# First-layer matmuls of a four-layer 1-D convolution tower on half the array's rows, four per clip in a row, with row stores and pads reordered

### What is the reference?

```python
def _cnorm(x, g, b):                      # over the 128 channels
    m = jnp.mean(x, axis=1, keepdims=True)
    v = jnp.var(x, axis=1, keepdims=True, ddof=1)
    return (x - m) * rsqrt(v + EPS) * g + b
h = relu(_cnorm(_conv(x, conv0_w, conv0_b, 5, 3), n0_w, n0_b))   # x (64,1,10240) -> (64,128,2048), 10 taps
h = relu(_cnorm(_conv(h, conv1_w, conv1_b, 4, 2), n1_w, n1_b))   # -> (64,128,512), 8 taps
h = relu(_cnorm(_conv(h, conv2_w, conv2_b, 2, 1), n2_w, n2_b))   # -> (64,128,256), 4 taps
h = relu(_cnorm(_conv(h, conv3_w, conv3_b, 2, 1), n3_w, n3_b))   # -> (64,128,128), 4 taps
...   # then an MLP for token importance, weighted pooling to 64 tokens, attention, experts
```

### What was edited?

The first layer's rows lie in `R` twice 33 rows deep, the first half of a clip's phases from partition 0 and the second half from partition 64, with the weights `W0` copied to partition 64. Each of a clip's four matmuls contracts 64 rows, lower and upper half in turn (`CONV0_ORDER`), and all four stand after the 10th matmul of `conv1` (after the 4th of `conv3` for the first clip of a step). A clip's load is four DMAs in place of two, and the store of a row is cut into pieces of 128 elements in place of 256. `rows(1)` goes ahead of `wides(0, 3)`; the load of the first clip of a set goes behind the pads; one `turn` per step goes from the 14th to the 22nd matmul, one `quad` from the 6th to the 8th; the reciprocals (`between`) go ahead of `low0`.

```diff
@@ -410,7 +410,7 @@
     ah_done, al_done, a_pads = s.ah_done, s.al_done, s.a_pads
     raw1, raw2 = raw_weights(sb["raw"])
     W2, z_gelu = second_weights(R), s.z_gelu
-    scratch = nc.dram_tensor("scratch", (2 * NTAP, B * T0), F32, kind="Internal").ap()
+    scratch = nc.dram_tensor("scratch", (NTAP, 2 * 2, B * T0 // 2), F32, kind="Internal").ap()
     roots_of = nc.dram_tensor("roots", (2 * GS, T1), F32, kind="Internal").ap()
     P0, V = bank[0:2] + bank[5:7], bank[4]
 
...
@@ -474,8 +474,9 @@
         def store(m):
             group, k = divmod(m, NTAP)
             sp.wait_ge(low_ready, m + 1)
-            rows = scratch[k:2 * NTAP:NTAP, group * SET * T0:(group + 1) * SET * T0]
-            sp.dma_start(rows.rearrange("i (p t) -> p i t", p=P), row_slot(m).bitcast(F32)).then_inc(row_out(m), 16)
+            rows = scratch[k, :, group * SET * T0 // 2:(group + 1) * SET * T0 // 2]
+            src = row_slot(m).bitcast(F32).rearrange("p i (h t) -> p (i h) t", h=2)
+            sp.dma_start(rows.rearrange("s (p t) -> p s t", p=P), src).then_inc(row_out(m), 16)
 
         def roots_stored(g):
             sp.wait_ge(rs_done, g)
...
@@ -513,8 +514,8 @@
             rows(0)
             if has(g, "batch"):
                 roots_stored(g)
+            rows(1)
             wides(0, 3)
-            rows(1)
             if g % SET_GROUPS == SET_GROUPS - 1 and set_at(g) + 1 < NSETS:
                 load_x(set_at(g) + 1)
             rows(2)
...
@@ -545,23 +546,29 @@
             if clip % SET == 0:
                 rows_stored(pool, clip // SET)
             if clip >= RSLOTS:
-                pool.wait_ge(conv0_done, 4 * (clip - RSLOTS) + 4)
-            src = scratch[:, clip * T0:(clip + 1) * T0]
-            pool.dma_start(R[0:2 * NTAP, slot, :], src).then_inc(r_in[slot], 16)
-            pool.dma_start(R[2 * NTAP:TAPROWS, slot, :], src[0:NTAP, :]).then_inc(r_in[slot], 16)
+                for h in range(2):
+                    pool.wait_ge(conv0_done[h], 2 * (clip - RSLOTS) + 2)
+            for h in range(2):
+                src = scratch.rearrange("k (i h) n -> (k i) h n", h=2)[:, h, clip * T0 // 2:(clip + 1) * T0 // 2]
+                at = h * (P // 2)
+                pool.dma_start(R[at:at + 2 * NTAP, slot, 0:T0 // 2], src).then_inc(r_in[slot], 16)
+                pool.dma_start(R[at + 2 * NTAP:at + TAPROWS, slot, 0:T0 // 2], src[0:2 * NTAP:2, :]).then_inc(r_in[slot], 16)
 
         for clip in range(RSLOTS):
             load(clip)
 
         def borders0(clip, slot):
 
-            if clip + RSLOTS < B:
+            first = (clip + RSLOTS) % SET == 0
+            if clip + RSLOTS < B and not first:
                 load(clip + RSLOTS)
             waits_behind(pool, x_in, 16, (h0_low, clip * 4 + 4), (conv1_done, clip - 1))
             t = A0[:, slot]
             for (r, c), (r1, c1) in (((2, 0), (2, 1)), ((3, 0), (1, 1)), ((0, T1 + 1), (2, T1)), ((1, T1 + 1), (1, T1))):
                 nc.gpsimd.tensor_copy(t[:, :, r, c:c + 1], t[:, :, r1, c1:c1 + 1].bitcast(F32))\
                     .then_inc(h0_pads, 1)
+            if clip + RSLOTS < B and first:
+                load(clip + RSLOTS)
 
         def borders(g, n, tile):
             level, s = tile
...
@@ -596,7 +603,8 @@
     def scalar(act, ahead_steps):
         last = TAPROWS
         for dst, src in ((cols[:, :], a["cols"]), (ident[:, :], a["ident"]),
-                         (w0[0:last + 1], a["w0"][0:last + 1]), (w0[last + 1:RROWS], a["w0"][last:last + 1]),
+                         (w0[0:2 * NTAP:2], a["w0"][0:NTAP]), (w0[1:2 * NTAP:2], a["w0"][NTAP:2 * NTAP]),
+                         (w0[2 * NTAP:last + 1], a["w0"][2 * NTAP:last + 1]), (w0[last + 1:RROWS], a["w0"][last:last + 1]),
                          (w0k[0:last + 1], a["w0k"][0:last + 1]), (w0k[last + 1:RROWS], a["w0k"][last:last + 1])):
             act.dma_start(dst, src).then_inc(const_in, 16)
 
...
@@ -630,9 +638,10 @@
         for m in range(NTAP):
             high(m)
 
-        def relu0(clip, slot, r):
-
-            act.wait_ge(conv0_done, clip * 4 + (r + 1))
+        def relu0(clip, slot, i):
+
+            r = CONV0_ORDER[i]
+            act.wait_ge(conv0_done[r // 2], clip * 2 + (r % 2 + 1))
             until(act, conv1_done, clip - 1)
             nc.scalar.activation(A0[:, slot, 0, r, 1:T1 + 1], P0[r][:, :], ACT.Relu).then_inc(h0_high, 1)
 
...
@@ -770,6 +780,7 @@
         chain(nc.vector.tensor_scalar(w0t[:, 0, :], w0p[:, :].bitcast(F32), part0[:, 2:3], None, ALU.mult))
         chain(nc.vector.memset(W0[:, :].bitcast(F32), 0.0))
         chain(nc.vector.scalar_tensor_tensor(W0[0:RROWS, :], w0t[:, 1, :], part0[:, 1:2], w0t[:, 0, :], ALU.mult, ALU.add))
+        chain(nc.vector.tensor_copy(W0[P // 2:P // 2 + RROWS, :], W0[0:RROWS, :].bitcast(F32)))
         def quadratic(j):
             i, d = j % NSTEP, j % 2
             dve.wait_ge(quad_done, j + 1)
...
@@ -833,8 +844,9 @@
 
         pull(split_taps(wc1, 0), 5)
 
-        def low0(clip, slot, r):
-            dve.wait_ge(h0_high, clip * 4 + (r + 1))
+        def low0(clip, slot, i):
+            r = CONV0_ORDER[i]
+            dve.wait_ge(h0_high, clip * 4 + (i + 1))
             nc.vector.scalar_tensor_tensor(A0[:, slot, 1, r, 1:T1 + 1], P0[r][:, :], 0.0,
                                            A0[:, slot, 0, r, 1:T1 + 1].bitcast(F32), ALU.max, ALU.subtract)\
                 .then_inc(h0_low, 1)
...
@@ -884,14 +896,13 @@
                 scale(m)
             if conv1:
                 for r in range(4):
+                    pull(between, 1)
                     low0(g * 4 + 1, 1, r)
                     if not has(g, "next"):
                         if r < 2:
                             w1_part(r)
                         else:
                             pull(ahead_steps, 1)
-                    if r >= 1:
-                        pull(between, 1)
             pull(between, 5)
             for m in rows_at(g, 1):
                 scale(m)
...
@@ -1000,13 +1012,15 @@
                 turn(j + 1)
             quad(j)
 
-        def conv0(clip, r, slot):
-            at = clip * 4 + r
-            if r == 0:
-                pe.wait_ge(r_in[slot], 32 * (clip // RSLOTS + 1))
-            until(pe, h0_low, at - 3)
-            nc.tensor.matmul(P0[r][:, :], W0[:, :], R[:, slot, :].rearrange("p (e r q) -> p r e q", e=CHUNKS, r=4)[:, r], start=True, stop=True)\
-                .then_inc(conv0_done, 1)
+        def conv0(clip, slot):
+            pe.wait_ge(r_in[slot], 64 * (clip // RSLOTS + 1))
+            for i in range(4):
+                h, j = divmod(CONV0_ORDER[i], 2)
+                until(pe, h0_low, clip * 4 + i - 3)
+                half = slice(h * P // 2, (h + 1) * P // 2)
+                cols_of = R[half, slot, 0:T0 // 2].rearrange("p (e r q) -> p r e q", e=CHUNKS, r=2)[:, j]
+                nc.tensor.matmul(P0[CONV0_ORDER[i]][:, :], W0[half, :], cols_of, start=True, stop=True)\
+                    .then_inc(conv0_done[h], 1)
 
         def conv1(g, s, fill):
 
...
@@ -1019,7 +1033,7 @@
                 tap = 4 * m + (r + 2) % 4
                 o = m + (1 if r < 2 else 0)
                 if n < 12:
-                    pe.wait_ge(h0_low, clip * 4 + r + 1)
+                    pe.wait_ge(h0_low, clip * 4 + CONV0_ORDER.index(r) + 1)
                 elif n == 12:
                     pe.wait_ge(h0_pads, clip * 4 + 4)
                 for w, x in PASSES:
...
@@ -1079,16 +1093,16 @@
             mm.then_inc(var_done, 1)
 
         pe.wait_ge(psetup, 1)
-        for r in range(4):
-            conv0(0, r, 0)
+        conv0(0, 0)
 
         def step(g, par):
             tiles = tiles_of(g, conv_tiles, FULL)
             conv1_on = has(g, "conv1")
-            def patch(r):
+
+            def patch():
 
                 if conv1_on and has(g, "next"):
-                    conv0(g * 4 + 4, r, 0)
+                    conv0(g * 4 + 4, 0)
 
             def fills(s):
 
...
@@ -1096,18 +1110,17 @@
                 if s == 0 and has(g, "batch"):
                     f[8] = lambda: variances(g - 1, 1 - par)
                 if step_at(g, s):
-                    f[14] = lambda: turn(step_at(g, s))
+                    f[14 if s < 3 else 22] = lambda: turn(step_at(g, s))
                 if s and step_at(g, s - 1):
                     f[4] = lambda: quad(step_at(g, s - 1))
                 if s == 3:
                     return f
-                f = {**f, **{1 + 5 * r: lambda r=r: conv0(g * 4 + (s + 1), r, (s + 1) % RSLOTS) for r in range(4)}}
+                f = {**f, 10: lambda: conv0(g * 4 + (s + 1), (s + 1) % RSLOTS)}
                 return f
 
-            in_conv3 = {4: lambda: patch(0), 9: lambda: patch(1)}
+            in_conv3 = {4: patch}
             if step_at(g, 3):
-                in_conv3[6] = lambda: quad(step_at(g, 3))
-            in_conv2 = {3: lambda: patch(2), 8: lambda: patch(3)}
+                in_conv3[8] = lambda: quad(step_at(g, 3))
             if conv1_on:
```

(18 more changed lines are left out.)

### What does the profiler show before the change?

One profiled execution on the slowest core, in us unless ns is written; L12 is line 12 of the kernel. 1 busy time (PEld: TensorE's weight loads), 2 busy tenths in 40 slices (PEclk: granted clock), 3 DMA queues, 4 the chain that ended last, 5 costly groups with the idle time before them and its releaser, 6 DMA issues.

```text
span 1131.3 us, 16086 instructions
## 1 busy us (share of the span) xinstructions
PE 1025.9 (91%) x5066; PEld 792.8 (70%) x5066; DVE 733.7 (65%) x1637; ACT 616.8 (55%) x1163; POOL 343.9 (30%) x764
## 2 busy tenths in 40 slices
PE   4299997999997999997999998899999999899998
PEld 3177765777765777765777776657777777678886
DVE  5657674677774677774677577663533646499983
ACT  2254564665664665663666566654434434467665
POOL 1522152222252222252233222100300503187841
PEclk9599998999998999998999999999999999999998
DMA  2512244223244133243323321203000000123222
GB/s 65 154 34 73 54 130 123 59 75 95 57 136 124 52 82 92 52 135 109 102 78 96 85 67 38 66 29 108 1 1 1 1 1 1 30 62 81 77 75 59
DMA packets 63203, 78.09 MB, mean 69 GB/s; under 512 B 16795, under 2 KB 45502, under 8 KB 60622
## 3 DMA queue, kind: packets, MB, share of 16 engines
q1 hardware_dynamic: 57474, 59.63, 17.9%
q0 software_dynamic: 5120, 17.31, 6.2%
q10 hardware_dynamic: 524, 0.12, 0.1%
HBM read 54.51 MB, written 13.93 MB: 60 GB/s over the span
## 4 chain that ended last, share of the span: by engine, by line
PE 61%; DVE 16%; issue 7%; ACT 6%; DMA 4%; POOL 3%; SPq 1%; ACTq 0%; DVEq 0%; POOLq 0%
PE bank L1026 21%; PE bank L1432 17%; PE bank L1051 7%; PE bank L1008 4%; DVE A L867 3%; DVE N L848 3%; PE bank L1076 2%; ACT AF L669 2%; PE bank L1884 2%; DMA scratch<-S 2%; PE bank L993 1%; PE bank L1445 1%; DVE ps L795 1%; DVE A L838 1%; DVE A L869 1%
## 5 line engine op out<-in xcount | busy, mean ns | idle before, releaser
L1026 PE MATMUL bank<-A,wc 128*128 128x512 f32 x1536 | 414.5, 405 | 23.9 <-POOL A L563 22.0
L1026 PEld LDWEIGHTS bank<-A,wc 128*128 128x128 f32 x1536 | 290.8, 192 | 103.6 <-POOL A L563 24.2
L838 DVE SCALAR_TENSOR_TENSOR A<-bank,A 128x512 fp32r<-128x512 f32 x256 | 171.3, 684 | 148.6 <-ACT A L637 146.9
L637 ACT ACTIVATE A<-bank 128x512 fp32r<-128x512 f32 x256 | 149.6, 597 | 128.1 <-PE bank L1008 124.9
L1432 PE MATMUL bank<-A,R 128*128 128x512 f32 x768 | 183.3, 392 | 3.8 <-ACT Y L1346 2.6
L1432 PEld LDWEIGHTS bank<-A,R 128*128 128x128 f32 x768 | 143.4, 188 | 40.0 <-ACT Y L1346 4.7
L1051 PE MATMUL bank<-A,wc 128*128 128x512 f32 x576 | 153.7, 402 | 16.1 <-DVE A L869 12.0
L1051 PEld LDWEIGHTS bank<-A,wc 128*128 128x128 f32 x576 | 105.9, 188 | 51.0 <-DVE A L869 23.1
L1008 PE MATMUL bank<-R,W 128*128 128x512 f32 x256 | 101.7, 402 | 24.2 <-DMA R<-scratch 24.2
L648 ACT ACTIVATE Y<-bank,bc 128x512 f32<-128x512 f32 x112 | 76.8, 686 | 81.1 <-PE bank L1026 58.0
L550 POOL DMA_DIRECT2D R<-scratch x64 | 34.2, 535 | 259.8 <-PE bank L1008 226.0
(11 more groups left out here) (150 smaller groups left out, 1298.4 us busy)
## 6 DMA issues: line engine op xcount, KB each, us to landing
RB<-roots SPq DMA_DIRECT2D x112, 256.0 KB, 3.8
scratch<-S SPq DMA_DIRECT2D x44, 256.0 KB, 2.9
R<-scratch POOLq DMA_DIRECT2D x64, 176.0 KB, 3.3
GW<-wx SPq DMA_DIRECT2D x64, 129.0 KB, 2.2
R<-scratch POOLq DMA_DIRECT2D x64, 88.0 KB, 3.7
xs<-in_xpad SPq DMA_DIRECT2D x4, 642.5 KB, 6.5
wx<-in_wr SPq DMA_DIRECT2D x1, 2064.0 KB
out<-O SPq DMA_DIRECT2D x16, 128.0 KB, 2.2
```

Source lines behind the costliest of these rows:

```text
L637: nc.scalar.activation(A0[:, slot, 0, r, 1:T1 + 1], P0[r][:, :], ACT.Relu).then_inc(h0_high, 1)
L838: nc.vector.scalar_tensor_tensor(A0[:, slot, 1, r, 1:T1 + 1], P0[r][:, :], 0.0, A0[:, slot, 0, r, 1:T1 + 1].bitcast(F32), ALU.max, ALU.sub ...
L1026: mm = nc.tensor.matmul(conv_bank(g, s)[:, :], wc1[:, w, tap, :], A0[:, s % 2, x, r, o:o + T1], start=(n == 0), stop=(n == 23))
```

### How long did it take before?

| | |
|---|---|
| median of 3 runs | 1132.22 us (1130.19 to 1132.94) |
| the profiled execution | 1133.09 us, span 1131.3 us |
| mean granted TensorE clock | 0.969 of full |
| TensorE / weight loads busy | 91% / 70% of the span |
| VectorE, ScalarE, GpSimd busy | 65%, 55%, 30% |
| first-layer matmuls (L1008) | 256, busy 101.7 us, mean 402 ns |
| L1026 (second layer), L1051 (third and fourth) | 1536 and 576 matmuls, mean 405 and 402 ns |

### Faster or slower?

New time over old: 1.0036, so close to no change.

The changed kernel took 1135.77 us (median of 7 runs, 1134.19 to 1136.67) against 1131.17 us for the kernel before on the same chip (1130.19 to 1132.94): ratio 1.0036, 95% interval 1.0025 to 1.0048. Its profiled execution has a span of 1134.8 us and a mean granted clock of 0.977, where before it was 1131.3 us and 0.969.

What follows compares the result with a forecast made beforehand. TensorE was taken to set the pace in the convolutions. Half rows -22, pads -26, the turn's wait -8 and costs +5 sum to -51 us: 1081 us predicted, 1064 to 1102.

Steps and rivals of the forecast that it cites:

- Half rows: First term, first-layer matmuls on TensorE: count stays 256, lower and upper half overlap; 22 us saved over 64 clips.
- the ratio 0.68: Start distance of 64-row to 128-row matmuls at 256 columns, 0.14 to 0.21 us; taken to save about 0.3 us a clip.
- The pads at the set borders: Second term, three set borders: TensorE's 22.0 us wait for pads and the low clock behind it nearly all go; 26 us saved.
- The turn's wait: Third term: TensorE's 8.7 us wait for VectorE at the turn goes with the turn eight matmuls later; 8 us saved.
- a pressed VectorE: Counter-term: a shorter step presses VectorE harder, so the waits of L1051 for it cost 3 us more.
- how the kernel could end slower: Halves don't overlap at 512 columns, 128-element pieces slow stores, conv1 waits 0.3 us on each clip: 1143 us; slower 0.03.
- The start: Counter-term: finer stores and two more loads ahead of the first matmul cost 2 us.

### Why the prediction of 1081 us was wrong

The change made the kernel 4.6 us slower by the medians (1131.17 to 1135.77 us; ratio of the runs 1.0036). The main cause is where the four first-layer matmuls were put: after the 10th matmul of the clip, where before the first stood after the 1st. VectorE works in a fixed order. Its work on the first layer's results (low0) had to wait longer for them, the quadratic work for the next set's rows stands behind low0 in that order, and the next turn (the transposes on TensorE that go on with those rows) waits for the quadratic work. The six steps that make those rows got 16.6 us longer. With the quadratic work put ahead of low0, and nothing else altered, the kernel took 1117.48 us, 18.3 us less, and the wait was gone.

- **Half rows were to save 22 us; in the stream they save at most about 4, and as placed here they cost 2.6.** This is the largest mis-sized term. That the halves overlap was right: a pair starts 3 to 4 ns apart. The failed step was to take the ratio 0.68 from the length of a row of eight half-row matmuls of 256 columns and to use it on groups of four between full-row ones. Each change between full and half rows delays the start at the change and the one behind it by 0.1 us, so a group pays four times 0.1 us for two pairs. What is left is 0.07 us a clip, 1.322 us with half rows for 1.389 with full rows, or 4.3 us over 64 clips if every clip gained it. With the same places and all 128 rows the kernel took 1133.14 us, 2.6 us less than with half rows, since a full-row group gives its first result 0.1 us sooner to the chain that the turn waits for; the twelve clips with that wait took 2.3 us less.
- **The ratio itself was misread.** 0.14 us was the length of the row over its seven steps, less a duration of 0.48; the last matmul lasts 0.376, which makes it 0.16. Nor are the steps even: in the single records two matmuls start 7 ns apart and the next pair starts 0.320 us behind the first (1034.771 and 1035.091), for 0.335 at 512 columns. The distance to the second pair hardly grew with the columns, and it stood in the trace before the change.
- **The pads at the set borders were to give 26 us; right in mechanism, somewhat large.** The pads are the border columns that GpSimd copies for the second layer; at a set border, where a new set of 16 clips begins, they had stood behind a load. The three steps with a set border got 19.6 us shorter in all, and with the old order at the borders alone the kernel took 1162.7 us, 26.9 us more. That the two differ is put down to a load being now four issues of GpSimd, 2.1 us, in place of two, which makes the old order dearer; no run shows this by itself. Pads' waits of 1.7, 3.5 and 1.6 us stay at the three borders: GpSimd waits for the rows to land and then issues eight loads, 4 us, between the pads of two clips.
- **The turn's wait was to go, 8 us; it rose from 8.7 to 15.4 us.** The prediction looked at the turn that was moved, in the fourth clip of a step. That wait did go, five times 1.7 us, but in four of the five steps a wait of 1.6 us of the third and fourth layer for VectorE came in its place, and their fourth clips got only 0.4 us shorter, 18.58 to 18.22. The turns in the second and third clip, which had no wait before, got 1.3 us each.
- **The place of the four was given no price.** The prediction did not follow what stands behind a first-layer result in VectorE's order and gave only 3 us to a pressed VectorE. VectorE was not pressed there, it was idle 2.33 us in such a clip. The three steps in which the next set's deviations are inverted lost 4.9 us, most of it by the same late place: with the four after the 5th matmul and the reciprocals behind low0 the kernel took 1116.49 us, and 3.9 of those 4.9 us came back, as did the 1.1 us that the last of the 16 steps had lost. The last 1.0 us is not explained by a run.
- **The prediction's account of how the kernel could end slower named the wrong grounds.** It had the stores slowed by their pieces of 128 elements and the second layer waiting for its four results in every clip. A store's landing took 2.7 us in the median for 2.9 before, and the steps without row work got 0.13 us shorter each.
- **The start**, up to the first second-layer matmul, cost 1.2 us, of the 2 allowed for; which of the finer stores, the further loads and the further setup instructions it was, was not tried.

Not tried either: half rows against full rows at a place where nothing waits for the first result, and the old kernel with its quadratic work ahead of low0.

### What carries over to other kernels?

Before an instruction is moved on the limiting engine, follow its result through the fixed orders of the other engines: a result that comes 2 us later here held everything that was queued behind its consumer, and VectorE, busy 64% of the span, was still the engine waited for. Read what a narrower tile saves from the last full matmul before the group to the second behind it, not from inside a run of narrow ones and not from busy time: here the group's own length said 0.27 us and the stream gained 0.07. A longer row of half-row matmuls would spread the price of its two changes over more pairs; at 512 columns no run here tried it. Moving an independent work item ahead of a late one in a strict order was worth 18 us here, with no less work.

### What did the runs show of the hardware?

- Two 64-row matmuls on the two halves of the array start 3 to 4 ns apart and run side by side, but four starts around and inside a group of two pairs come 0.32 to 0.34 us apart in place of 0.232. The second pair's weight loads start 0.1 us after the first pair's matmuls (562.705 for 562.598), take 186 ns, and its matmuls start 45 ns behind their end, at 562.936. The second full-row matmul behind the group shows the same: its load starts 107 ns after the matmul before (563.370 for 563.263).
- The delay belongs to the change of rows and is paid once for each. In a row of four pairs of 128 columns, in the kernel before, the pairs start 0.213, 0.112 and 0.112 us apart, and full-row matmuls of that width 0.109.
- The Trainium skill, "TensorE: Matmul & The Clock Gate", Part 3, has weight loads overlap with matmuls in flight only where the row group differs; another sentence of it allows a background weight buffer too. The first of these does not explain the late loads: between full-row matmuls, all on the same rows, each load starts 3 ns after a matmul does (563.834 for 563.831) and runs beside it for 187 ns, and the third and fourth pair of the row above follow without delay on the halves that the pairs before them use. Why the load behind a change comes 0.1 us later stays open; no run here took the loads apart from the matmuls.
- Busy time is a union: the 256 first-layer matmuls fell from 101.7 to 47.9 us busy, while a group gave the stream back 0.07 us.
- With the old order at the set borders, a standstill of 11.3 us is followed by 6 us at a granted clock of 0.56, in which 17 matmuls run where 27 did at full clock. The ten that are missing are some 2.3 us (an estimate, at 0.232 us each) which the wait's length does not show. The kernel before had 0.55 after a wait of 7.4 us.
